# Mixture of experts: three slots for split expert weights in place of two, and expert loops unrolled by six

## The edit

Split weights and down weights have three slots each, expert number modulo three, while the raw buffers stay two. POOL and SP wait for the tiles of the expert three before. Each tile's slot number, before the expert number's lowest bit, is now computed with a multiplication and a shift, two operations more on DVE for each half of the table. The loops over experts on SP and POOL cover six experts a pass, with three experts before and five after them outside the loop. The store buffers and the transposed products now lie in the memory of the routing logits.

```diff
@@ constants
+SLOTS = 3
+THIRD_MUL, THIRD_SHIFT = 11, 5
@@ route: table of the tiles' slots
-                link(dve.tensor_scalar(parity_i[:, t], expert_i[:, t], 1, None, ALU.bitwise_and))
+                link(dve.tensor_scalar(third_i[:, t], expert_i[:, t], float(THIRD_MUL), None, ALU.mult))
+                link(dve.tensor_scalar(third_i[:, t], third_i[:, t], THIRD_SHIFT, None, ALU.logical_shift_right))
+                link(dve.scalar_tensor_tensor(third_i[:, t], third_i[:, t], -float(SLOTS), expert_i[:, t], ALU.mult, ALU.add))
@@ routed
-    w_hi, w_lo = sb("w_hi", [P, 2, 2 * W3], F32R), sb("w_lo", [P, 2, 2 * W3], F32R)
-    w_down = sb("w_down", [P, 2, W3])
+    w_hi, w_lo = sb("w_hi", [P, SLOTS, 2 * W3], F32R), sb("w_lo", [P, SLOTS, 2 * W3], F32R)
+    w_down = sb("w_down", [P, SLOTS, W3])
     nought = sb("nought", [P, 1])
     rows = [sb(f"r_rows{n}", [P, 2, E]) for n in range(U // 2)]
     x_hi = [sb(f"x_hi{n}", [P, EC, P], F32R) for n in range(2)]
     x_lo = [sb(f"x_lo{n}", [P, EC, P], F32R) for n in range(2)]
     act_g = [sb(f"r_act_g{n}", [P, I]) for n in range(2)]
     prod = [sb(f"r_prod{n}", [P, I]) for n in range(2)]
-    aT = [sb(f"aT{n}", [P, IC, P]) for n in range(2)]
-    ys = [sb(f"r_ys{n}", [P, 2, E]) for n in range(U // 2)]
+    spare_cols = g["LG"][:, :, :].rearrange("p t x -> p (t x)")
+    ys = [spare_cols[:, n * 2 * E:(n + 1) * 2 * E].rearrange("p (t e) -> p t e", e=E) for n in range(U // 2)]
+    aT = [spare_cols[:, (2 + n) * I:(3 + n) * I].rearrange("p (j l) -> p j l", j=IC) for n in range(2)]
     pG, pU = [ps(f"G{n}") for n in range(2)], [ps(f"U{n}") for n in range(2)]
     pX = [ps(f"X{n}") for n in range(2)]
     pA, pD = ps("A"), ps("D")
     names = "turned xhi xlo gu_done silu_done mul_done aturned a_out down_done y_out"
     s = {n: sem(n) for n in names.split()}
     rows_in, y_stored = [sem(f"rows_in{n}") for n in range(U // 2)], [sem(f"y_stored{n}") for n in range(U // 2)]
-    raw_in = [[sem(f"raw_in{n}{j}") for j in range(3)] for n in range(2)]
+    raw_in = [[sem(f"raw_in{n}{j}") for j in range(2)] for n in range(2)]
+    down_landed = [sem(f"down_landed{n}") for n in range(SLOTS)]
     w_lead, w_ready, down_in, nought_set, noted = sem("w_lead"), sem("w_ready"), sem("down_in"), sem("nought_set"), g["noted"]
 
     def wait(eng, name, value):
         if not isinstance(value, int) or value > 0:
             eng.wait_ge(s[name], value)
+
+    def experts(eng, step):
+
+        for e in range(SLOTS):
+            step(e, e % 2, e % SLOTS, e // SLOTS)
+        loops = (X - SLOTS) // (2 * SLOTS)
+        with eng.Fori(0, loops) as n:
+            for i in range(2 * SLOTS):
+                step(n * (2 * SLOTS) + (SLOTS + i), (SLOTS + i) % 2, i % SLOTS, n * 2 + (1 + i // SLOTS))
+        for e in range(SLOTS + loops * 2 * SLOTS, X):
+            step(e, e % 2, e % SLOTS, e // SLOTS)
 
     def through(it, k):
 
@@ -1423,52 +1441,49 @@
     with nc.Block() as block:
         @block.sync
         def _(sp):
-            def load(e, k, n):
+            def load(e, k, slot, use):
 
                 w = rw_d[bass.ds(e, 1), :, :].rearrange("a p w -> p (a w)")
                 for j in range(2):
-                    if not isinstance(e, int):
+                    if not isinstance(e, int) or e >= 2:
                         sp.wait_ge(w_ready, e * 2 + (j - 3))
                     sp.dma_start(raw[k][:, j * W3:(j + 1) * W3], w[:, j * W3:(j + 1) * W3]).then_inc(raw_in[k][j], 16)
-                if not isinstance(e, int):
-                    first_tile = sp.value_load(start_i[0:1, bass.ds(e - 1, 1)], min_val=1, max_val=SLOT_TILES)
+                if not isinstance(e, int) or e >= SLOTS:
+                    first_tile = sp.value_load(start_i[0:1, bass.ds(e - (SLOTS - 1), 1)], min_val=1, max_val=SLOT_TILES)
                     sp.wait_ge(s["down_done"], first_tile)
-                sp.dma_start(w_down[:, k, :], w[:, 2 * W3:3 * W3]).then_inc(raw_in[k][2], 16)
-
-            load(0, 0, 0)
-            load(1, 1, 0)
-            with sp.Fori(1, X // 2) as n:
-                load(n * 2, 0, n)
-                load(n * 2 + 1, 1, n)
-            for k in range(2):
-                sp.wait_ge(raw_in[k][2], 16 * X // 2)
+                sp.dma_start(w_down[:, slot, :], w[:, 2 * W3:3 * W3]).then_inc(down_landed[slot], 16)
+
+            experts(sp, load)
+            for n in range(SLOTS):
+                sp.wait_ge(down_landed[n], 16 * len(range(n, X, SLOTS)))
 
         @block.gpsimd
         def _(pool):
-            def split(e, k, n):
-
-                if not isinstance(e, int):
-                    first_tile = pool.value_load(start_i[0:1, bass.ds(e - 1, 1)], min_val=1, max_val=SLOT_TILES)
+            def split(e, k, slot, use):
+
+                if isinstance(e, int):
+                    landed = (e // 2 + 1) * 16
+                else:
+                    landed = (e - k) * 8 + 16
+                late = not isinstance(e, int) or e >= SLOTS
+                if late:
+                    first_tile = pool.value_load(start_i[0:1, bass.ds(e - (SLOTS - 1), 1)], min_val=1, max_val=SLOT_TILES)
                 for j in range(2):
                     w = slice(j * W3, (j + 1) * W3)
-                    pool.wait_ge(raw_in[k][j], n * 16 + 16)
-                    if not isinstance(e, int):
+                    pool.wait_ge(raw_in[k][j], landed)
+                    if late:
                         if j == 0:
                             pool.wait_ge(s["gu_done"], first_tile)
-                        apart(pool, noted, e)
-                    pool.tensor_tensor(w_hi[:, k, w], raw[k][:, w], nought[:, :].broadcast_to([P, W3]), ALU.add).then_inc(w_lead, 1)
+                        pool.sem_inc(noted, 1)
+                    pool.tensor_tensor(w_hi[:, slot, w], raw[k][:, w], nought[:, :].broadcast_to([P, W3]), ALU.add).then_inc(w_lead, 1)
                     pool.wait_ge(w_lead, e * 2 + (j + 1))
-                    pool.tensor_tensor(w_lo[:, k, w], raw[k][:, w], w_hi[:, k, w], ALU.subtract).then_inc(w_ready, 1)
-                pool.wait_ge(raw_in[k][2], n * 16 + 16)
+                    pool.tensor_tensor(w_lo[:, slot, w], raw[k][:, w], w_hi[:, slot, w], ALU.subtract).then_inc(w_ready, 1)
+                pool.wait_ge(down_landed[slot], use * 16 + 16)
                 pool.sem_inc(down_in, 1)
 
             pool.memset(nought[:, :], 0.0).then_inc(nought_set, 1)
             pool.wait_ge(nought_set, 1)
-            split(0, 0, 0)
-            split(1, 1, 0)
-            with pool.Fori(1, X // 2) as n:
-                split(n * 2, 0, n)
-                split(n * 2 + 1, 1, n)
+            experts(pool, split)
 
         @block.tensor
         def _(pe):
@@ -1480,7 +1495,7 @@
                 mm.then_inc(s["turned"], 1)
 
             def tile_slot(it, k):
-                return pe.value_load(parity_i[0:1, bass.ds(it * U + k, 1)], min_val=0, max_val=1)
+                return pe.value_load(third_i[0:1, bass.ds(it * U + k, 1)], min_val=0, max_val=SLOTS - 1)
 
             def weights(w, slot, at, n):
                 return w[:, bass.ds(slot, 1), at:at + n].rearrange("p a w -> p (a w)")
```

More of the change, by code:

```diff
@@ L46 @@
 ROUND = 4
+SLOTS = 3
+THIRD_MUL, THIRD_SHIFT = 11, 5
+assert all(e * THIRD_MUL >> THIRD_SHIFT == e // SLOTS for e in range(X))
 NSLOT = SLOT_TILES * P
@@ L110, in build @@
         expert_i = keep("expert_i", [P, SLOT_TILES], I32)
-        parity_i = keep("parity_i", [P, SLOT_TILES], I32)
+        third_i = keep("third_i", [P, SLOT_TILES], I32)
         start_i = keep("start_i", [P, X], I32)
@@ L989, in shared @@
         rank, upto, onehot, iota_f = g["LG"], g["upto"], g["onehot"], g["iota_f"]
-        expert_i, parity_i, start_i, rounds_i = (g[n] for n in ("expert_i", "parity_i", "start_i", "rounds_i"))
+        expert_i, third_i, start_i, rounds_i = (g[n] for n in ("expert_i", "third_i", "start_i", "rounds_i"))
         count, tiles_f, tiles_upto, start_f, base = (sb(n, [P, X]) for n in ("count", "tiles_f", "tiles_upto", "start_f", "base"))
@@ L1359, in routed @@
 def routed(nc, scope, g):
-    ident, expert_i, parity_i, start_i, rounds_i = (g[n] for n in ("ident", "expert_i", "parity_i", "start_i", "rounds_i"))
+    ident, expert_i, third_i, start_i, rounds_i = (g[n] for n in ("ident", "expert_i", "third_i", "start_i", "rounds_i"))
     xs_t, ys_t, rw_d = g["xs_t"], g["ys_t"], g["rw_d"]
```

## What the kernel has to compute

```python
def layer(x):                                   # x: 8 x 1024 x 256, float32
    h = layernorm(x) * (1 + ca) + sa
    x = x + ga * linear_attention(h, W_qkv, W_out)
    h = layernorm(x) * (1 + cb) + sb
    return x + gb * ffn(h)

def ffn(h):                                     # 8192 tokens, 32 experts, top 1
    x = h.reshape(-1, 256)
    shared = (silu(x @ sg) * (x @ su)) @ sd
    logits = x @ gate_w
    ids, score = argmax(logits), sigmoid(max(logits))
    order = argsort(ids)
    xs = (x * score)[order]
    g, u = grouped_mm(xs, routed_gate), grouped_mm(xs, routed_up)     # per expert 256 x 512
    d = grouped_mm(silu(g) * u, routed_down)                          # per expert 512 x 256
    return shared + d[argsort(order)]
```

## Where the time went without the edit

| | |
|---|---|
| time, median of 3 | 1528.5 us (1528.04 to 1530.32) |
| profiled execution: its own time | 1532.49 us |
| profiled execution: span | 1531.0 us |
| PE busy | 1328.0 us (87%) |
| PE weight loads busy (overlap PE) | 1121.7 us (73%) |
| DVE / ACT / POOL busy | 722.3 / 686.5 / 728.7 us |
| POOL, w_hi (x64) and w_lo (x64) | 121.1 and 151.7 us, mean 1892 and 2370 ns |
| first w_lo on POOL to last r_D product on PE | 871.5 to 1363.6 us |

### Its profile

The page is one execution under the profiler, slowest core; times in us unless marked ns, Lnnn a source line. Parts: engine busy times, 40 slices in busy tenths (PEclk is TensorE's granted clock), DMA queues, the critical chain, the costliest instruction groups (busy, mean ns, idle before and its releaser), DMA issues. The chain is left out here.

```text
span 1531.0 us, 31737 instructions
## 1 busy us (share of the span) xinstructions
PE 1328.0 (87%) x10035; PEld 1121.7 (73%) x10037; DVE 722.3 (47%) x1475; ACT 686.5 (45%) x1215; POOL 728.7 (48%) x566
## 2 busy tenths in 40 slices
PE   4787889999999999627999599899999899869997
PEld 2676778887878888516887488778878678758886
DVE  3666666656565656365776322121212112115666
ACT  2565757777777777412332133232323223223332
POOL 1222535353544444430367666465564655424664
PEclk8798999999999999857999799999999999989999
DMA  6700020210202020122244534444444544423443
GB/s 204 230 2 1 22 70 22 69 61 28 89 7 82 14 75 14 35 82 83 89 163 147 190 127 138 156 144 166 151 137 140 176 150 137 137 90 96 142 140 111
DMA packets 94618, 157.63 MB, mean 103 GB/s; under 512 B 7512, under 2 KB 72536, under 8 KB 94304
## 3 DMA queue, kind: packets, MB, share of 16 engines
q1 hardware_dynamic: 59872, 99.70, 19.7%
q0 software_dynamic: 11008, 33.57, 6.8%
q10 hardware_dynamic: 23680, 23.60, 4.8%
HBM read 103.85 MB, written 52.99 MB: 102 GB/s over the span
## 5 line engine op out<-in xcount | busy, mean ns | idle before, releaser
L1459 POOL TENSOR_TENSOR w_hi<-raw,nought 128x1024 fp32r<-128x1024 f32 x64 | 121.1, 1892 | 186.1 <-DMA raw<-in_rw 173.3
L1596 DVE TENSOR_TENSOR r_prod<-r_U,r_act_g 128x512 f32<-128x512 f32 x84 | 58.1, 692 | 270.1 <-ACT r_act_g L1558 260.5
L700 POOL TENSOR_SCALAR_AFFINE_SELECT A<-A 128x1536 f32<-128x1536 f32 x64 | 102.3, 1599 | 141.6 <-ACT A L634 141.5
L1558 ACT ACTIVATE r_act_g<-r_G 128x512 f32<-128x512 f32 x84 | 50.2, 597 | 250.7 <-PE r_U L87 250.7
L1515 PE MATMUL r_D<-w_down,aT 128*128 x672 | 159.1, 380 | 1.6 <-ACT r_ys L1572 1.6
L1461 POOL TENSOR_TENSOR w_lo<-raw,w_hi 128x1024 fp32r<-128x1024 f32 x64 | 151.7, 2370 | 5.0
L1515 PEld LDWEIGHTS r_D<-w_down,aT 128*128 128x128 f32 x672 | 121.1, 190 | 15.3 <-issue 2.3
L1074 POOL DMA_INDIRECT slot_rows<-s_to_scale,s_where x64 | 71.7, 1121 | 85.7 <-DVE s_where L1225 67.7
L85 PE MATMUL r_G<-w_hi,x_lo 128*128 x168 | 76.6, 456 | 35.2 <-POOL w_lo L1461 32.4
L680 POOL TENSOR_TENSOR qz<-qT,k_sums 128x512 f32<-128x512 f32 x33 | 42.1, 1275 | 124.1 <-DVE k_sums L761 124.1
L1170 ACT ACTIVATE s_act_g<-s_pG 128x512 f32<-128x512 f32 x64 | 38.3, 599 | 133.6 <-PE s_pU L87 133.6
(11 more groups left out here) (216 smaller groups left out, 3930.9 us busy)
## 6 DMA issues: line engine op xcount, KB each, us to landing
raw<-in_rw SPq DMA_DIRECT2D x64, 512.0 KB, 5.4
w_down<-in_rw SPq DMA_DIRECT2D x32, 512.0 KB, 3.8
slot_rows<-X SPq DMA_DIRECT2D x24, 512.0 KB, 6.2
r_rows<-slot_rows ACTq DMA_DIRECT2D x44, 256.0 KB, 3.0
slot_results<-r_ys ACTq DMA_DIRECT2D x42, 256.0 KB, 3.0
X<-in_x SPq DMA_DIRECT2D x8, 1024.0 KB, 12.2
h_rows<-h POOLq DMA_DIRECT2D x32, 256.0 KB, 2.6
s_rows<-h_rows SPq DMA_DIRECT2D x16, 512.0 KB, 4.4
```

The lines of the kernel that those rows point to most:

```text
L700: pool.affine_select(out=a, in_=a, compare_op=ALU.is_ge, fill=0.0, base=0, pattern=[[0, 12], [1, P]], channel_multiplier=-1).then_inc(s["s ...
L1459: pool.tensor_tensor(w_hi[:, k, w], raw[k][:, w], nought[:, :].broadcast_to([P, W3]), ALU.add).then_inc(w_lead, 1)
L1596: dve.tensor_tensor(prod[j % 2][:, :], pU[j % 2][:, :], act_g[j % 2][:, :], ALU.mult).then_inc(s["mul_done"], 1)
```

## Timing with the edit

Faster: a run takes 1.8% less time than it did.

| | before | after |
|---|---|---|
| time, median | 1529.41 us (1528.04 to 1531.47, 4 runs) | 1501.79 us (1500.34 to 1503.20, 4 runs) |
| ratio to before | | 0.982 (0.9806 to 0.9834) |
| profiled execution: its own time | 1532.49 us | 1501.89 us |
| profiled execution: span | 1531.0 us | 1500.4 us |
| PE busy | 1328.0 us (87%) | 1319.9 us (88%) |

What follows compares the result with a forecast made beforehand. PE was taken as the limit nearly everywhere in the routed stage, lacking split weights. Waits 25 plus clock 10 minus added work 1 gave 34 us off 1528.5, so 1495 us, range 1485 to 1508.

Steps and rivals of the forecast that it cites:

- the longest of seven waits (7.2 us) stays: Routed stage, PE: the 7.2 us wait for a low half, read as the one at the stage's start, is untouched by three slots.
- six waits of 25.2 us go: Routed stage, PE: the other six waits for low halves of split weights, 4.2 us each, should all go.
- the cause is the order on SP's queue: SP: down weights of expert e wait for down products of e-2; the raw load of e+1 is issued only behind them.
- two small experts in a row are too short: Routed stage: two two-tile experts in a row fall some 3 to 4 us short of covering raw load and split.
- the one instance from which the prediction argued: SP to POOL: raw load issued at 1196.1 us, last low half ready at 1209.6 us, 13.5 us later; down-weight issues 10.4 us apart.
- the split weights' third slot, by which POOL may start earlier, adds to this: POOL: its own condition is also released one expert, at least 10.4 us, earlier, helping to cover the 4.2 us wait.
- a wait costs between 0 and 3.2 us beyond itself through the clock: PE's clock in stretches with a wait: 1.7 us extra per wait on average, 10 us for six.
- the added code costs 1 us or less: Two small DVE operations per half of the expert table, hidden or under 1 us, and larger loop bodies on SP and POOL.
- the sum of 34 us: Whole kernel: total gain forecast, 25 + 10 - 1 = 34 us from 1528.5 us.
- nothing after the stage takes the gain back: After the routed stage: the gain is kept in full, since each block waits for all engines.
- forecast 35: Six tiles with a wait: 25 us of idle time plus 10 us of clock.

## Looking back

### Why the prediction was right, and where it missed

Forecast was 1495 us, between 1485 and 1508; measured were 1501.8 us. The main cause of the measured outcome: six waits of PE for split weights went, because the third slot of the down weights let SP issue the next expert's raw load one expert earlier. Four kernels with the same new code differ only in whose tiles SP and POOL wait for. With the down weights' third slot in use and the split weights' not, the kernel took 1501.67 us, the same as with both (1501.79 us); with only the split weights' third slot in use it took 1527.73 us, with neither 1526.94 us. The kernel before took 1530.02 us on the chip of these experiments.

- That the longest of seven waits (7.2 us) stays and six waits of 25.2 us go: right to the tenth. PE's waits for the low half of a split fell from 32.4 us in 7 waits to 7.2 us in one.
- That the cause is the order on SP's queue, with the raw load behind the down weights' wait, and that two small experts in a row are too short: right. It holds for all six waits: each is for an expert behind two experts of two tiles each (experts 7, 11, 17, 22, 24 and 30, counted from 0; in the changed kernel a two-tile expert takes 10.4 to 11.0 us and a larger one 15.6 us or more). Up to expert 30 such a pair stands ahead of only one more, 23, and that was the one instance from which the prediction argued, the raw load issued at 1196.1 us. Its low half was ready at 1209.6 us and PE first used it at 1211.1 us, without a wait, since the wait for expert 22, 3.66 us, had already held PE up. Where PE did wait, for expert 24, load and split take as long (issued at 1212.23 us, ready at 1226.05 us, 13.8 us), and it is the need that comes earlier, 9.5 us after the issue.
- That the split weights' third slot, by which POOL may start earlier, adds to this: it wasn't needed. With POOL held as before the change, the last half of expert 24 was still ready 4.5 us ahead of its use.
- That a wait costs between 0 and 3.2 us beyond itself through the clock, 10 us for six: the size was near, 11.4 us, but both bounds were misread, so the closeness is in part luck. The 0 came from a stretch of 40 us at a clock of 1.00, 1080 to 1120 us; its wait ended at 1120.25 us, and the clock fell just behind the stretch's end: the next 40 us have 0.96, which is 1.6 us. The 3.2 us came from a stretch at 0.92, 1200 to 1240 us, into which the falls behind two waits come (ended at 1199.20 and 1226.40 us), 1.6 us each. The rows, before:

```profile
1120.00:1160.00 40.00, 39.75 (x190) 33.04 (x191) 7.82 (x14) 12.34 (x28) 20.77 (x11) 0.96 0.42 138
```

```profile
1120.25 0.49 PE L85 MATMUL r_G<-w_hi,x_lo 128*128 x1 [3.74 <-POOL w_lo L1461]
...
1199.20 0.49 PE L85 MATMUL r_G<-w_hi,x_lo 128*128 x1 [3.66 <-POOL w_lo L1461]
...
1226.40 0.50 PE L85 MATMUL r_G<-w_hi,x_lo 128*128 x1 [4.65 <-POOL w_lo L1461]
```

- That the added code costs 1 us or less: it cost nothing. With all of it and neither third slot in use the kernel was 0.19% faster than before (0.04% to 0.34%), about 3 us.
- What the sum of 34 us left out, at nothing and without a reason, is what waits do to the tiles behind them. In the kernel before, the five to ten tiles behind each wait, or fewer where the next wait came first, ran faster than tiles that nothing had stopped, and with the waits these faster tiles went too: the 76 tiles without a wait took 6.0 us more (396.9 to 402.9 us). With the same code and the waits put back they took 396.7 us, so this belongs to the waits and not to the code. A wait of 4.2 us is thus in part regained by the tiles behind it, about 1 us for each.
- The stage's last tile took another 1.9 us, 8.8 us in place of 6.9 us: its products began after 1.86 us of idle time, and eight of them ran at half clock, 1.6 us more, where the kernel before had 1.51 us of idle time and kept its clock. With the down weights' third slot alone in use, at the same time of the whole kernel, this tile took 7.16 us at full clock, so the 1.6 us are seen in one execution and can't be called a cost of the change.
- That nothing after the stage takes the gain back: right. From the last tile to the end it was 174.5 us before and 173.6 us after.

In the traced pair the six tiles gave 36.6 us (forecast 35), the other tiles and the last one took 7.9 us back (forecast nothing), and outside the tiles 1.8 us were gained (forecast a loss of 1 us), which makes the 30.6 us between the two traces. The medians differ by 27.6 us, as the traced execution of the kernel before was 3.1 us longer than its median. So of the 6.4 us that are missing from the 34 us, the trace accounts for 3.4 us, and 3.0 us go with the spread between executions.

Where the faster tiles gain is seen between the transposes (r_X) and the first product (r_G) of a tile. Tile 33 of 0 to 83, the fifth behind a wait, before, timeline:

```profile
1062.71 0.38 PE L1479 MATMUL r_X<-ident,r_rows 128*128 128x128 f32 x2
...
1062.85 0.48 PE L85 MATMUL r_G<-w_hi,x_lo 128*128 x1
```

And the same tile, after, with no wait ahead of it:

```profile
1049.66 0.38 PE L1494 MATMUL r_X<-ident,r_rows 128*128 128x128 f32 x2
...
1050.19 0.49 PE L88 MATMUL r_G<-w_hi,x_lo 128*128 x1
```

From the start of the one to the start of the other it is 0.14 us before and 0.53 us after. In this place PE reads the tile's expert and slot numbers and checks its semaphores, so that it is plausible that its sequencer has a lead after a wait and has lost it five to ten tiles later. What the lead consists of was not tried, and stays open.

### What to carry to other kernels

When an engine waits for prepared data, follow the chain back to the transfer's issue and look at what stands ahead of it on the same queue: here a wait for one buffer (down weights) held back the load of another, and only that buffer needed the third slot. Price a wait of a busy PE at more than its idle time where the clock falls in it, and at less for the tiles that it lets run faster behind it; here removing 25.2 us of waits gave 36.6 us, of which 6.0 us were lost again in the other tiles. When a clock is read over a long stretch, look where in the stretch the wait ends: the fall may lie in the next one. An instance that is to carry an argument should be one at whose end the engine really waited.

### What the runs showed of the hardware that wasn't expected

**A stopped PE runs faster afterwards.** The tiles behind a wait repeat 5.44, 5.02, 5.10, 5.19 us in the kernel before; in the kernel after, the same tiles take 5.72, 5.14, 5.4 (5.2 to 5.5) and 5.19 us. The pattern goes with the waits and not with the code: the 76 tiles take 396.9 us in the old code, and 396.7 and 397.8 us in the new code with the waits back (neither third slot in use, and that of the split weights alone); they take 402.9 and 403.3 us without the waits (both in use, and that of the down weights alone). Why is open.

**An idle time under 2 us can cost the clock, or not.** Windows of 4 us at the stage's last tile, after (PE, PEld, DVE, ACT, POOL busy, granted clock, DMA share, GB/s):

```profile
1316.00:1320.00 4.00, 3.45 (x18) 2.62 (x16) 0.69 (x1) 1.47 (x3) 0.00 (x0) 1.00 0.37 123
1320.00:1324.00 4.00, 2.68 (x8) 2.14 (x9) 0.00 (x0) 0.00 (x0) 0.00 (x0) 0.74 0.01 2
1324.00:1328.00 4.00, 4.00 (x19) 3.33 (x18) 0.69 (x1) 1.08 (x2) 0.00 (x0) 0.84 0.01 4
```

And at the same place with the third slot of the down weights alone in use:

```profile
1316.00:1320.00 4.00, 3.40 (x18) 2.57 (x16) 0.69 (x1) 1.47 (x3) 0.00 (x0) 1.00 0.36 125
1320.00:1324.00 4.00, 2.82 (x12) 2.32 (x13) 0.00 (x0) 0.00 (x0) 0.00 (x0) 1.00 0.01 2
1324.00:1328.00 4.00, 3.14 (x18) 2.57 (x17) 0.69 (x1) 1.99 (x4) 0.00 (x0) 1.00 0.03 11
```

The idle time ahead of the first product was 1.86 us in the one and 1.78 us in the other, PE's code is the same, and the first then had eight products of 0.6 us in place of 0.4 us, 1.6 us in all, while the second had none (tile of 7.16 us). In the kernel before, the wait of 4.65 us ahead of the product at 1226.40 us left the clock at full for two products, and the following ones took 0.6 us. So a single short gap's price can't be read off another one; the mean of the six waits was 1.9 us, each between 1.4 and 2.7 us.
